# Activations left in PSUM, a router built from two Silu values, an earlier second batch, and ungated GpSimd subtractions

## The chip, the cores and the metric

One core of one Trainium2 chip. The metric is the device time of one execution in microseconds, lower is better.

## The reference, cut to what matters

Tokens x (2 batches of 256, width 128) attend to a context (2 x 512), then pass a mixing layer and a mixture of 8 experts of which each token takes 2:

```python
x = x + attention(layernorm(x), ctx, ctx)
h = layernorm(x); n = layer_norm(h, g1, be1)
x2 = h + n + (n @ mix_w + mix_b)
n2 = layer_norm(x2, g2, be2)
probs = softmax(n2 @ router_w)             # 512 tokens x 8 experts
combine = probs where among the top 2, else 0
hid = silu(n2 @ w1[e] + b1[e])             # per expert: 128 -> 512
y[e] = hid @ w2[e] + b2[e]
out = x + x2 + sum_e combine[:, e] * y[e]
```

## The kernel before, in words

The program is written per engine, with hand-placed semaphores; each engine runs its own list in order. T is 4 token tiles of 128, two per batch; E is 8 experts; FC is 4 chunks of 128 hidden units per expert, so there are NCH = 32 chunks. LAST = 28 is the first chunk of the last expert.

**Attention and norms** run first. GpSimd computes each inverse deviation with a power instruction, `rstd1_of(b)` (L293 to L295, 128x4) and `rstd2_of(b)` (L297 to L300, 128x2). VectorE makes x1 (`attended`, L538), `zb` (L584), `x2` (`make_x2`, L591), its statistics (L600), the normalised `u2` (`make_u2`, L604; in the trace it has the name qn) and, after TensorE turned it (`turn_u2`, L887), the high part `n2h` (L609) and the low part `n2l` (L615). ScalarE makes the full `n2T` (`turned_n2`, L414); for the second batch it reads the same bank as VectorE and so waits for `n2h_ready`. VectorE finishes `variances2(0)` of batch 0 before it takes up `attended(3)`.

**A float32 product is three passes** of a float32r product (`three_passes`, L907 to L914): high by high (L910), low by high (L911), high by low (L914). Each weight and each activation is therefore split: the high part is a rounding copy, the low part is a subtraction.

**The expert loop.** TensorE makes chunk n of the hidden layer in a PSUM bank (`hidden`, L935), the first EARLY = 6 chunks per batch half by half (`early_hidden`, L916), and after LAG = 6 chunks projects chunk n - 6 (`project`, L948) into the y bank of its expert. ScalarE runs `silu(n)` (L440 to L447) from the PSUM bank into the SBUF ring `hid` of H_BUFS = 4 (the trace calls it probs), and `high_part(n - 1)` (L449 to L453) into `hidh`. VectorE runs `low_part(n)` (L705 to L716): `hidl = hid - hidh`, both read from SBUF; for n below DVE_HIGH = 2 it also makes `hidh` (L709). The bank of chunk n is free once silu(n) has run: there are 4 ring banks and 3 more for chunks 4 to 6. Between its low parts VectorE has the router (after chunk 3), the turned weights (L703), the high parts of the weights of experts 4 to 7 (L475, L479), `weigh(e)` (L718 to L732) at chunk 4e + WEIGH_LAG, with WEIGH_LAG = 11, and `last_b2` (L734). The last expert is projected directly (`project_last`, L962) and the result written out.

**The router.** TensorE makes the logits (L903) after all early chunks of both batches; VectorE takes the negated maximum (L624); ScalarE does 4 Exp with sum (L438), after which its table is changed for Silu; project(0) waits for all 4. VectorE takes the top 8 (L684), marks them with match_replace (L692) and multiplies (L694, L698). The weights are turned on TensorE (L980), copied (L703), written to DRAM by SP (L236) and spread over all partitions (L239, 7 transfers); `weigh(e)` waits for its own.

**GpSimd** makes the low parts of the weights, `first_low` (L272 to L274) and `second_low` (L276 to L278). After `first_low(2)` and `second_low(1)` it waits for 4 low parts of VectorE (`hidl_ready`, FIRST_ALONE). It also adds the residuals (L283) and the weighted experts (L328). hidden(4e) waits for w1l of expert e, project(4e) for w2l.

TensorE runs products on zeros (`keep_warm`, L774) where it would stand idle in the first part.

Of the kernel before, what the change touches and what calls it, by code (L numbers as in the profile page):

```python
# [13 lines left out]
P = 128  # L14
# [5 lines left out]
def xattn_moe_kernel(nc: bass.Bass, x, ctx_kv, g1, be1, mix_w, mix_b, g2, be2, router_w, w1, b1, w2, b2, out):  # L20
# [14 lines left out]
    H_BANKS = 4  # L35
    H_BUFS = 4
# [15 lines left out]
    WARM_SECOND = 8  # L52
# [11 lines left out]
    with ExitStack() as stack:  # L64
# [3 lines left out]
        def sem(name):  # L68
# [76 lines left out]
        gate = sb("gate", [P, T, 2 * E])  # L145
        gate_rest = sb("gate_rest", [P, T, 2 * E])
# [38 lines left out]
        logit_ready, negtop_ready, gate_ready, pads_ready, weight_ready, weightT_tp, weightT_ready = (  # L185
            sem(n) for n in ("logit_ready", "negtop_ready", "gate_ready", "pads_ready", "weight_ready", "weightT_tp", "weightT_ready"))
# [15 lines left out]
        def chunk_ps(n):  # L202

            return more_hid_ps.get(n, hid_ps[n % H_BANKS])
# [41 lines left out]
        def _(pool):  # L246
# [46 lines left out]
            def rstd1_of(b):  # L293
                pool.wait_ge(var1_ready, 2 * (b + 1))
                nc.gpsimd.tensor_tensor(rstd1[:, norm1[b]], var_eps[:, norm1[b]], minus_half[:], ALU.pow).then_inc(rstd1_ready, 1)  # L295
# [7 lines left out]
            rstd1_of(0)  # L303
            rstd2_of(0)
            rstd1_of(1)
# [4 lines left out]


            pool.wait_ge(hidl_ready, FIRST_ALONE)
# [19 lines left out]
        def _(act):  # L332
# [77 lines left out]

            act.wait_ge(shift2_ready, 1)
            nc.scalar.activation(u2[:, 1], x2[:, 1], ACT.Identity, bias=shift2[:, 1:2], scale=rstd2[:, 1:2]).then_inc(u2_act, 1)

            def turned_n2(b):  # L414
                act.wait_ge(u2_tp, b + 1)
                if b > 0:
                    act.wait_ge(n2h_ready, b + 1)
                nc.scalar.activation(n2T[:, tok(b)], n2T_ps[b][:, 0:S], ACT.Identity, bias=const_cols[:, BE2],
                                     scale=const_cols[:, G2]).then_inc(n2T_ready, 1)
# [10 lines left out]
            second_high(3)  # L430
            turned_n2(1)
            shifted(2)
            shifted(3)

            act.wait_ge(pads_ready, 1)
            for i in range(T):
                act.wait_ge(negtop_ready, 1)
                nc.scalar.activation(gate[:, i, 0:E], logit_ps[:, i * E:(i + 1) * E], ACT.Exp, bias=negtop[:, i:i + 1],  # L438
                                     accum_out=gate_sum[:, i:i + 1]).then_inc(gate_ready, 1)

            def silu(n):
                act.wait_ge(hid_mm, n + 1)

                if n >= H_BUFS:
                    act.wait_ge(hidl_ready, n - H_BUFS + 1)
                nc.scalar.activation(hid[:, n % H_BUFS], chunk_ps(n)[:], ACT.Silu,  # L446
                                     bias=const_cols[:, n:n + 1]).then_inc(hid_ready, 1)  # L447

            def high_part(n):  # L449
                act.wait_ge(hid_ready, n + 1)  # L450
                if n >= H_BUFS:
                    act.wait_ge(hid_used, n - H_BUFS + 1)
                nc.scalar.copy(hidh[:, n % H_BUFS], hid[:, n % H_BUFS]).then_inc(hidh_ready, 1)  # L453

            for n in range(NCH):
                silu(n)
                if DVE_HIGH < n <= LAST:
                    high_part(n - 1)

        @block.vector  # L460
        def _(dve):
# [21 lines left out]
            nc.vector.memset(gate[:], -1.0).then_inc(pads_ready, 1)  # L483
            step(nc.vector.memset(wanted[:], -1.0))
# [105 lines left out]

            def make_x2(i):  # L591

                b, k = i // TB, i % TB
                dve.wait_ge(mix_ready, (b + 1) * TB)
                dve.wait_ge(zb_ready, i + 1)
                c = norm1[b].start + k
                nc.vector.scalar_tensor_tensor(out=x2[:, i], in0=mix_ps[b][:, k * D:(k + 1) * D], scalar=rstd1[:, c:c + 1],
                                               in1=zb[:, i], op0=ALU.mult, op1=ALU.add).then_inc(x2_ready, 1)
# [23 lines left out]
            def route_top():  # L622
                dve.wait_ge(logit_ready, 1)
                nc.vector.reduce_max(negtop[:], logit_ps[:, 0:T * E].rearrange("p (t e) -> p t e", e=E), AX_X,  # L624
                                     negate=True).then_inc(negtop_ready, 1)
# [24 lines left out]
            shift1_of(0)  # L650
            make_x2(0)
            make_x2(1)
            x2_stats(0)
# [3 lines left out]
            attended(3)  # L657
            x1_stats(3)
            aggregate(1)
            variances1(1)  # L660
# [3 lines left out]
            make_zb(2)  # L664
            make_zb(3)
            n2_high(0)
            make_x2(2)
            make_x2(3)
            n2_low(0)
            x2_stats(2)  # L670
            x2_stats(3)
            shift1_of(1)
            aggregate(1, second)
            variances2(1)
            make_u2(2)
# [5 lines left out]
            def route_largest():  # L681
                dve.wait_ge(gate_ready, T)
                for i in range(T):
                    step(nc.vector.max(top8[:, i], gate[:, i, 0:E]))  # L684
                settle()
                step(nc.vector.reciprocal(gate_rec[:], gate_sum[:]))
                step(nc.vector.tensor_copy(wanted[:, :, 0:TOP_K], top8[:, :, 0:TOP_K]))

            def route_pick():
                settle()  # L690
                for i in range(T):
                    step(nc.vector.match_replace(gate_rest[:, i], wanted[:, i], gate[:, i], 0.0))  # L692
                settle()
                step(nc.vector.tensor_tensor(picked[:], gate[:, :, 0:E], gate_rest[:, :, 0:E], ALU.subtract))  # L694

            def route_weights():
                settle()
# [7 lines left out]
            def low_part(n):  # L705

                if n < DVE_HIGH:
                    dve.wait_ge(hid_ready, n + 1)
                    nc.vector.tensor_copy(hidh[:, n], hid[:, n]).then_inc(first_hidh_ready, 1)  # L709
# [5 lines left out]
                nc.vector.tensor_tensor(hidl[:, n % H_BUFS], hid[:, n % H_BUFS], hidh[:, n % H_BUFS].bitcast(F32),  # L715
# [27 lines left out]
            for n in range(LAST):  # L743
                low_part(n)
                if n == ROUTE_AT:
                    route_largest()
                    route_pick()
                    route_weights()
                if n == ROUTE_TURNED_AT:
                    route_turned()  # L750
                if n % FC == 3 and n // FC + ACT_HIGH < E:
                    first_high(n // FC + ACT_HIGH)
                    if n // FC + ACT_HIGH < E - 1:
                        second_high(n // FC + ACT_HIGH)
# [18 lines left out]
        def _(pe):  # L773
            def keep_warm(products, spare=warm_ps):  # L774

                for _ in range(products):
                    nc.tensor.matmul(spare, zeros[:, 0:P], zeros[:, 0:spare.shape[1]], start=True, stop=True)  # L777
# [109 lines left out]
            def turn_u2(b):  # L887
                for k in range(TB):
# [6 lines left out]
                    if b == 0:  # L895
                        last = turn(n2h_ps[b], k, u2[:, i])
# [19 lines left out]
            def early_hidden(n, b):  # L916
# [10 lines left out]
                if b == 0 and n > 3:  # L927
                    pe.wait_ge(x2_ready, (n - 3) * TB)
# [5 lines left out]
            def hidden(n):  # L934

                e, w = n // FC, slice((n % FC) * P, (n % FC + 1) * P)
                if n in more_hid_ps:
# [9 lines left out]
            def project(n):  # L947
# [5 lines left out]
                if n == 0:  # L953

                    pe.wait_ge(gate_ready, T)
# [7 lines left out]
            def project_last(*chunks):  # L963
# [6 lines left out]
                for i in range(T):  # L970
                    for n in chunks:
                        last = nc.tensor.matmul(last_y_ps[i][:, 0:D], hid[:, n % H_BUFS, i * P:(i + 1) * P],  # L972
# [4 lines left out]
            def turn_weights():  # L977
                pe.wait_ge(weight_ready, 1)
                pe.wait_ge(hid_ready, EARLY + 1)
# [5 lines left out]
            for n in range(EARLY):  # L985
                early_hidden(n, 0)
            keep_warm(WARM_SECOND, warm_second_ps)
            turn_u2(1)
            keep_warm(2 * WARM_INPUTS, warm_second_ps)
            for n in range(EARLY):  # L990
                early_hidden(n, 1)
            logits()
            for n in range(EARLY, NCH):
# [3 lines left out]
                if n == EARLY + 3:  # L997
# [35 lines left out]
```

## Time and profile before

| | |
|---|---|
| median of 3 runs | 88.62 us (88.44 to 89.17) |
| the profiled execution: its own time | 88.48 us |
| its span | 86.4 us |
| its mean granted TensorE clock | 0.98 |

The span is from the first to the last instruction seen; 2.08 us of the time lie around it. Rows of the trace say when an instruction starts and how long it is busy, counted from the span's start.

### The profile page before, as it was taken

Reading aid. Unit: us, or ns where it says so; the run is one execution under the profiler, and the core shown is the slowest. Engines: PE = TensorE matmul, PEld = TensorE weight load, DVE = VectorE, ACT = ScalarE, POOL = GpSimd, SP = SyncE. Lnnn points to the kernel's source line nnn. Section 1 sums busy time; section 2 is a strip of 40 time slices with the busy share of each in tenths; the row PEclk is TensorE's granted clock in tenths of the full one; section 3 lists DMA queues with packets and bytes.
Section 4 is the critical chain, followed back from the end, with each engine's and each line's share of the span. In section 5 each row is a group of like instructions: output and inputs, shape, how many; then the busy total and the mean of one; then the engine's idle time right before and its main releaser. Section 6 shows DMA issues by size and latency. Waiting matters only on the chain.

```text
span 86.4 us, 1262 instructions
## 1 busy us (share of the span) xinstructions
PE 73.5 (85%) x366; PEld 54.1 (63%) x366; DVE 65.2 (75%) x156; ACT 52.8 (61%) x114; POOL 40.6 (47%) x42
## 2 busy tenths in 40 slices
PE   4997999964989694099969996999999997999970
PEld 2254469953479492077646664688787884888960
DVE  2595898689573400297999999998999999993580
ACT  4264988732590507999707774799964998682000
POOL 5258555423416600003999959000792394709200
PEclk9999999999999999958999999999999999999999
DMA  0868599998000000000000068910000000000004
GB/s 23 248 160 241 127 342 351 333 331 263 4 0 0 0 0 4 0 0 0 0 0 0 15 152 301 342 55 0 0 0 0 0 0 0 0 4 8 0 0 121
DMA packets 9234, 7.40 MB, mean 86 GB/s; under 512 B 696, under 2 KB 7308, under 8 KB 9228
## 3 DMA queue, kind: packets, MB, share of 16 engines
q1 hardware_dynamic: 8700, 7.06, 27.0%
q10 hardware_dynamic: 528, 0.26, 1.0%
q8 instruction: 3, 0.05, 0.3%
q14 instruction: 3, 0.02, 0.1%
HBM read 7.04 MB, written 0.28 MB: 85 GB/s over the span
## 4 chain that ended last, share of the span: by engine, by line
PE 42%; DVE 26%; POOL 10%; ACT 7%; issue 7%; DMA 3%; SPq 0%; DVEq 0%; ACTq 0%; POOLq 0%
PE bank L914 10%; DVE hidl L715 9%; PE bank L910 9%; PE bank L911 8%; PE bank L972 4%; PE bank L819 4%; DMA xs<-in_x_dram 3%; PE bank L781 3%; POOL pT L328 3%; POOL rstd L295 3%; ACT probs L446 2%; PE bank L842 2%; POOL w1l L274 2%; POOL rstd L261 2%; ACT hidh L453 1%
## 5 line engine op out<-in xcount | busy, mean ns | idle before, releaser
L715 DVE TENSOR_TENSOR hidl<-probs,hidh 128x512 fp32r<-128x512 f32 x28 | 29.1, 1077 | 0.8 <-ACT hidh L453 0.7
L446 ACT ACTIVATE probs<-bank,const_cols 128x512 f32<-128x512 f32 x32 | 21.9, 698 | 8.3 <-DVE hidl L715 7.9
L274 POOL TENSOR_TENSOR w1l<-w1s,w1h 128x512 fp32r<-128x512 f32 x8 | 11.7, 1467 | 14.8 <-DVE hidl L715 10.8
L453 ACT CAST hidh<-probs 128x512 fp32r<-128x512 f32 x26 | 16.2, 625 | 0.9 <-PE bank L914 0.9
L914 PE MATMUL bank<-n2l,w1h 128*128 128x512 f32 (+1 forms) x38 | 14.0, 370 | 1.2 <-DVE n2l L618 1.2
L910 PE MATMUL bank<-n2h,w1h 128*128 128x512 f32 (+1 forms) x38 | 14.2, 375 | 0.5 <-POOL w1l L274 0.5
L328 POOL TENSOR_TENSOR pT<-pT 128x512 f32<-128x512 f32 x5 | 7.9, 1573 | 13.9 <-DVE pT L726 13.7
L910 PE MATMUL bank<-hidh,w2h 128*128 128x512 f32 x28 | 11.5, 412 | 3.2 <-DVE hidh L709 3.2
L911 PE MATMUL bank<-n2h,w1l 128*128 128x512 f32 (+1 forms) x38 | 13.8, 364 | 0.0
L914 PE MATMUL bank<-hidl,w2h 128*128 128x512 f32 x28 | 12.1, 431 | 1.5 <-DVE hidl L715 1.4
L911 PE MATMUL bank<-hidh,w2l 128*128 128x512 f32 x28 | 11.3, 404 | 0.0
L278 POOL TENSOR_TENSOR w2l<-w2s,w2h 128x512 fp32r<-128x512 f32 x7 | 10.4, 1486 | 0.8 <-DVE w2h L479 0.8
L777 PE MATMUL bank<-zeros 128*128 128x512 bf16 (+1 forms) x31 | 8.2, 408 | 1.2 <-DVE zeros L481 1.2
L914 PEld LDWEIGHTS bank<-n2l,w1h 128*128 128x128 f32 x38 | 7.3, 191 | 2.7 <-DVE n2l L618 1.6
L910 PEld LDWEIGHTS bank<-n2h,w1h 128*128 128x128 f32 x38 | 7.3, 191 | 2.6 <-ACT probs L446 1.1
L914 PEld LDWEIGHTS bank<-hidl,w2h 128*128 128x128 f32 x28 | 5.3, 191 | 5.4 <-DVE hidl L715 4.6
L910 PEld LDWEIGHTS bank<-hidh,w2h 128*128 128x128 f32 x28 | 5.5, 196 | 4.9 <-issue 3.6
L911 PEld LDWEIGHTS bank<-n2h,w1l 128*128 128x128 f32 x38 | 7.3, 192 | 1.0
L911 PEld LDWEIGHTS bank<-hidh,w2l 128*128 128x128 f32 x28 | 5.5, 198 | 1.3
L726 DVE SCALAR_TENSOR_TENSOR pT<-bank,const_cols,weight_all 128x512 f32<-128x512 f32 x7 | 5.1, 741 | 1.4 <-PE bank L914 1.4
L777 PEld LDWEIGHTS bank<-zeros 128*128 128x128 bf16 x31 | 3.1, 110 | 3.4 <-issue 1.7
L842 PE MATMUL bank<-kv,pT 128*128 128x128 f32 x32 | 4.2, 275 | 0.0
(116 smaller groups left out, 107.4 us busy)
## 6 DMA issues: line engine op xcount, KB each, us to landing
w1s<-in_L_ffn_w_dram SPq DMA_DIRECT2D x8, 256.0 KB, 6.1
w2s<-in_L_ffn_w_dram SPq DMA_DIRECT2D x8, 256.0 KB, 6.1
weight_all<-weight_rows SPq DMA_DIRECT2D x7, 256.0 KB, 5.0
kv<-in_ctx_dram ACTq DMA_DIRECT2D x1, 256.0 KB, 2.9
xs<-in_x_dram SPq DMA_DIRECT2D x2, 128.0 KB, 3.0
kv<-in_ctx_dram SPq DMA_DIRECT2D x1, 256.0 KB, 3.5
out_dram<-result SPq DMA_DIRECT2D x2, 128.0 KB, 1.9
mixw<-in_L_ffn_mix_w_dram SPq DMA_DIRECT2D x1, 64.0 KB, 1.8
```

Source lines behind the costliest of these rows:

```text
L274: nc.gpsimd.tensor_tensor(w1l[:, e], w1s[:, e], w1h[:, e].bitcast(F32), ALU.subtract).then_inc(w1l_ready, 1)
L278: nc.gpsimd.tensor_tensor(w2l[:, e], w2s[:, e], w2h[:, e].bitcast(F32), ALU.subtract).then_inc(w2l_ready, 1)
L328: nc.gpsimd.tensor_tensor(acc, acc if e > 1 else y_part[:, 0], y_part[:, e % 2], ALU.add).then_inc(acc_ready, 1)
L446: nc.scalar.activation(hid[:, n % H_BUFS], chunk_ps(n)[:], ACT.Silu, bias=const_cols[:, n:n + 1]).then_inc(hid_ready, 1)
L453: nc.scalar.copy(hidh[:, n % H_BUFS], hid[:, n % H_BUFS]).then_inc(hidh_ready, 1)
L715: nc.vector.tensor_tensor(hidl[:, n % H_BUFS], hid[:, n % H_BUFS], hidh[:, n % H_BUFS].bitcast(F32), ALU.subtract).then_inc(hidl_ready, 1)
L726: nc.vector.scalar_tensor_tensor(out=y_part[:, e % 2], in0=y_ps[e % Y_BANKS][:], scalar=const_cols[:, bias:bias + 1], in1=weight_all[:, e] ...
L777: nc.tensor.matmul(spare, zeros[:, 0:P], zeros[:, 0:spare.shape[1]], start=True, stop=True)
L842: last = nc.tensor.matmul(attn_ps[i][:, 0:D], pT[:, i, j * P:(j + 1) * P], kv[:, i // TB, j], start=(j == 0), stop=(j == KC - 1))
L910: nc.tensor.matmul(ps, high, moving_high, start=start, stop=False)
L911: nc.tensor.matmul(ps, low, moving_high, start=False, stop=False)
L914: return nc.tensor.matmul(ps, high, moving_low, start=False, stop=stop)
```

## The change

- **Activations stay in PSUM.** silu(n) writes back to the bank that it read, for all chunks but the last expert's; the high and the low part read the bank. The bank is freed by the low part, no longer by silu. There are 5 ring banks in place of 4, the first 7 chunks have a bank each, and hidh and hidl have 8 buffers in place of 4.
- **Router.** exp(d) is computed as silu(d - 1) over silu(1 - d) up to a common factor, with d the logit less the maximum: one VectorE operation makes `below` = d - 1, two ScalarE operations make the Silu values, VectorE divides and multiplies. The top 8 are taken of `below`. The pieces stand after chunks 2, 3 and 4. No Exp is left after the attention, and the Silu table is loaded by a dummy operation after first_high(2). project(0) waits for `below` alone. The turned weights are read out after chunk 6.
- **Second batch moved up.** attended(3) and what follows it stand ahead of x2_stats(0) on VectorE, x2 of batch 1 ahead of u2(0). `rstd1_of` is two instructions of 128x2, and `rstd1_of(1)` stands ahead of `rstd2_of(0)`. n2h and n2T of batch 1 have a bank each, filled by a turn each, so the wait between them goes. EARLY is 5: turn_u2(1) stands after three early chunks of batch 0, the logits after two of batch 1.
- **GpSimd** no longer waits for VectorE's low parts before first_low(3).
- **ScalarE** does second_high(3), shifted(2) and shifted(3) after silu(4), (5) and (6); VectorE casts the later weights after chunks 5, 9, 13 and 17 in place of 3, 7, 11 and 15. WEIGH_LAG is 13.

```diff
-    H_BANKS = 4
-    H_BUFS = 4
+    H_BANKS = 5
+    H_BUFS = 8
...
-    WEIGH_LAG = 11
-    FIRST_ALONE = 4
-    ROUTE_AT = 3
-    ROUTE_TURNED_AT = 5
-    EARLY = 6
+    WEIGH_LAG = 13
+    ROUTE_AT = 2
+    ROUTE_TURNED_AT = 6
+    HIGH_AT = 5
+    EARLY = 5
+    MORE = 7
...
-    WARM_NORMS = 4
+    WARM_NORMS = 8
...
+        first_hid_ps = [bank[5], bank[7], bank[1], bank[6], bank[0], bank[3], bank[4]]
+        hid_ps, y_ps = [bank[5], bank[7], bank[1], bank[6], bank[4]], [bank[2], bank[0], bank[3]]
...
+        def activated(n):
+
+            return chunk_ps(n)[:] if n < LAST else hid[:, n % FC]
...
             rstd1_of(0)
+            rstd1_of(1)
             rstd2_of(0)
-            rstd1_of(1)
             rstd2_of(1)
...
-            pool.wait_ge(hidl_ready, FIRST_ALONE)
...
+            nc.scalar.activation(warm[:], warm[:], ACT.Silu)
+
             act.wait_ge(shift2_ready, 1)
...
+            def router_silu():
+
+                act.wait_ge(below_ready, 1)
+                nc.scalar.activation(silu_below[:], below[:, :, 0:E], ACT.Silu).then_inc(silu_ready, 1)
+                nc.scalar.activation(silu_above[:], below[:, :, 0:E], ACT.Silu, scale=-1.0).then_inc(silu_ready, 1)
...
-                if n >= H_BUFS:
-                    act.wait_ge(hidl_ready, n - H_BUFS + 1)
-                nc.scalar.activation(hid[:, n % H_BUFS], chunk_ps(n)[:], ACT.Silu,
+                nc.scalar.activation(activated(n), chunk_ps(n)[:], ACT.Silu,
                                      bias=const_cols[:, n:n + 1]).then_inc(hid_ready, 1)
...
-                nc.vector.tensor_tensor(hidl[:, n % H_BUFS], hid[:, n % H_BUFS], hidh[:, n % H_BUFS].bitcast(F32),
+                nc.vector.tensor_tensor(hidl[:, n % H_BUFS], activated(n), hidh[:, n % H_BUFS].bitcast(F32),
                                         ALU.subtract).then_inc(hidl_ready, 1)
...
+            def route_pick():
+                dve.wait_ge(silu_ready, 2)
+                step(nc.vector.reciprocal(above_rec[:], silu_above[:]))
+                settle()
+                step(nc.vector.tensor_tensor(gate[:], silu_below[:], above_rec[:], ALU.mult))
+                for i in range(T):
+                    step(nc.vector.match_replace(below_rest[:, i], wanted[:, i], below[:, i], 0.0))
...
                 if n == ROUTE_AT:
                     route_largest()
+                if n == ROUTE_AT + 1:
                     route_pick()
+                if n == ROUTE_AT + 2:
                     route_weights()
...
-                    pe.wait_ge(hid_ready, n - H_BANKS + 1)
+                    pe.wait_ge(hidl_ready, n - MORE + 1 if n < MORE + FC else n - H_BANKS + 1)
...
-                    pe.wait_ge(gate_ready, T)
+                    pe.wait_ge(below_ready, 1)
+                if n == FC:
+                    pe.wait_ge(hidl_ready, n + 1)
```

## Rows read from the trace of the kernel before

**Rows 1.** The page, 40 slices of 2.16 us: granted TensorE clock in tenths.
```profile
PEclk9999999999999999958999999999999999999999
```
**Rows 2.** Waits: who waited for whom, us in total, times, longest.
```profile
POOL w1l L274 <- DVE hidl L715: 10.8, 1, 10.8
ACT probs L446 <- DVE hidl L715: 7.9, 8, 2.7
PEld bank L914 <- DVE hidl L715: 4.6, 8, 1.1
PE bank L910 <- DVE hidh L709: 3.2, 1, 3.2
```
**Rows 3.** Windows of the expert loop (stretch, length, busy, clock).
```profile
36.70:40.00 3.30, 3.29 (x8) 2.51 (x9) 2.83 (x5) 3.30 (x7) 0.00 (x0) 0.54 0.00 0
72.40:79.60 7.20, 7.17 (x32) 5.85 (x33) 5.92 (x8) 4.65 (x8) 3.39 (x3) 1.00 0.01 3
79.60:86.40 6.80, 4.12 (x37) 3.88 (x35) 3.38 (x7) 0.00 (x0) 0.86 (x1) 1.00 0.13 39
```
**Rows 4.** Timeline, 15 to 36.5 us: start, busy, instruction, idle before it.
```profile
20.19 0.35 DVE L542 SCALAR_TENSOR_TENSOR x<-bank,probrec,xs 128x128 f32<-128x128 f32 x1
...
21.34 0.15 DVE L573 SCALAR_TENSOR_TENSOR shift<-meanvar,rstd 128x2 f32<-128x2 f32 x1
...
29.18 0.54 DVE L618 TENSOR_TENSOR n2l<-n2T,n2h 128x256 fp32r<-128x256 f32 x1 [0.76 <-ACT n2T L418]
...
29.78 0.39 PE L914 MATMUL bank<-n2l,w1h 128*128 128x256 f32 x1 [0.81 <-DVE n2l L618]
...
32.50 0.19 PEld L910 LDWEIGHTS bank<-n2h,w1h 128*128 128x128 f32 x1
...
34.12 1.28 ACT L446 ACT_TABLE_LOAD   x1
```
**Rows 5.** Groups by form on VectorE, ScalarE and GpSimd: count | busy, mean ns.
```profile
L715 DVE TENSOR_TENSOR hidl<-probs,hidh 128x512 fp32r<-128x512 f32 x28 | 29.1, 1077 | 0.8 <-ACT hidh L453 0.7
...
L521 DVE COPY kTs<-bank 128x512 f32<-128x512 f32 x1 | 0.7, 692 | 0.9 <-PE bank L781 0.9
L764 DVE TENSOR_TENSOR resid_acc<-bank,resid 128x512 f32<-128x512 f32 x1 | 0.7, 691 | 0.8 <-PE bank L781 0.8
L536 DVE RECIPROCAL probrec<-probsum 128x1 f32<-128x1 f32 x4 | 0.6, 152 | 0.0
...
L686 DVE RECIPROCAL gate_rec<-gate_sum 128x4 f32<-128x4 f32 x1 | 0.2, 178 | 0.0
...
L446 ACT ACTIVATE probs<-bank,const_cols 128x512 f32<-128x512 f32 x32 | 21.9, 698 | 8.3 <-DVE hidl L715 7.9 <-PE bank L914 0.2
L453 ACT CAST hidh<-probs 128x512 fp32r<-128x512 f32 x26 | 16.2, 625 | 0.9 <-PE bank L914 0.9
...
L347 ACT COPY kTs<-bank 128x512 f32<-128x512 f32 x1 | 0.6, 587 | 0.4 <-PE bank L781 0.4
...
L295 POOL TENSOR_TENSOR rstd<-var_eps,minus_half 128x4 f32<-128x4 f32 x2 | 2.1, 1073 | 0.6 <-DVE var_eps L563 0.6
...
L299 POOL TENSOR_TENSOR rstd<-var_eps,minus_half 128x2 f32<-128x2 f32 x2 | 1.4, 702 | 5.4 <-DVE var_eps L568 5.4
```
**Rows 6.** The tile weight_all: its transfers.
```profile
DMA to landing us min/median/max: 3.4/5.0/5.5
```
**Rows 7.** Timeline of the loop and the tail: VectorE with and without GpSimd beside it.
```profile
43.20 0.72 DVE L475 CAST w1h<-w1s 128x512 fp32r<-128x512 f32 x1
...
47.20 3.28 DVE L715 TENSOR_TENSOR hidl<-probs,hidh 128x512 fp32r<-128x512 f32 x2
...
57.01 1.88 DVE L715 TENSOR_TENSOR hidl<-probs,hidh 128x512 fp32r<-128x512 f32 x3
...
77.74 2.72 POOL L328 TENSOR_TENSOR pT<-pT 128x512 f32<-128x512 f32 x2 [2.50 <-DVE pT L726]
...
79.68 0.75 DVE L726 SCALAR_TENSOR_TENSOR pT<-bank,const_cols,weight_all 128x512 f32<-128x512 f32 x1 [1.36 <-PE bank L914]
```

More of the change, by code:

```diff
@@ L293, in rstd1_of @@
             def rstd1_of(b):
-                pool.wait_ge(var1_ready, 2 * (b + 1))
-                nc.gpsimd.tensor_tensor(rstd1[:, norm1[b]], var_eps[:, norm1[b]], minus_half[:], ALU.pow).then_inc(rstd1_ready, 1)
+                c = norm1[b]
+                for half in (slice(c.start + TB, c.stop), slice(c.start, c.start + TB)):
+                    pool.wait_ge(var1_ready, 2 * (b + 1))
+                    nc.gpsimd.tensor_tensor(rstd1[:, half], var_eps[:, half], minus_half[:, 0:TB], ALU.pow).then_inc(rstd1_ready, 1)
             def rstd2_of(b):
@@ L452, in high_part @@
                     act.wait_ge(hid_used, n - H_BUFS + 1)
-                nc.scalar.copy(hidh[:, n % H_BUFS], hid[:, n % H_BUFS]).then_inc(hidh_ready, 1)
+                nc.scalar.copy(hidh[:, n % H_BUFS], activated(n)).then_inc(hidh_ready, 1)
             for n in range(NCH):
                 silu(n)
+                if n == DVE_HIGH:
+                    router_silu()
                 if DVE_HIGH < n <= LAST:
                     high_part(n - 1)
+                if n == 4:
+                    second_high(3)
+                if n == 5:
+                    shifted(2)
+                if n == 6:
+                    shifted(3)
         @block.vector
@@ L622, in route_top @@
             def route_top():
+                logits = logit_ps[:, 0:T * E].rearrange("p (t e) -> p t e", e=E)
                 dve.wait_ge(logit_ready, 1)
-                nc.vector.reduce_max(negtop[:], logit_ps[:, 0:T * E].rearrange("p (t e) -> p t e", e=E), AX_X,
-                                     negate=True).then_inc(negtop_ready, 1)
+                step(nc.vector.reduce_max(negtop[:], logits, AX_X, negate=True))
+                settle()
+                nc.vector.scalar_tensor_tensor(out=below[:, :, 0:E], in0=logits, scalar=-1.0,
+                                               in1=negtop[:].unsqueeze(2).broadcast_to([P, T, E]),
+                                               op0=ALU.add, op1=ALU.add).then_inc(below_ready, 1)
             row_max(0)
@@ L649, in _ @@
             make_zb(1)
-            shift1_of(0)
             make_x2(0)
             make_x2(1)
+            attended(3)
+            x1_stats(3)
+            aggregate(1)
+            variances1(1)
+            shift1_of(0)
             x2_stats(0)
@@ L656, in _ @@
             variances2(0)
[L657 to L660, printed above, removed]
+            make_zb(2)
+            make_zb(3)
+            make_x2(2)
+            make_x2(3)
             dve.wait_ge(rstd2_ready, 1)
@@ L681, in route_largest, with route_weights @@
             def route_largest():
-                dve.wait_ge(gate_ready, T)
+                dve.wait_ge(below_ready, 1)
                 for i in range(T):
-                    step(nc.vector.max(top8[:, i], gate[:, i, 0:E]))
+                    step(nc.vector.max(top8[:, i], below[:, i, 0:E]))
+                settle()
+                step(nc.vector.tensor_copy(wanted[:, :, 0:TOP_K], top8[:, :, 0:TOP_K]))
+            def route_pick():
+                dve.wait_ge(silu_ready, 2)
+                step(nc.vector.reciprocal(above_rec[:], silu_above[:]))
+                settle()
+                step(nc.vector.tensor_tensor(gate[:], silu_below[:], above_rec[:], ALU.mult))
+                for i in range(T):
+                    step(nc.vector.match_replace(below_rest[:, i], wanted[:, i], below[:, i], 0.0))
+            def route_weights():
+                settle()
+                step(nc.vector.tensor_reduce(gate_sum[:], gate[:], AX_X, ALU.add))
+                step(nc.vector.scalar_tensor_tensor(out=picked[:], in0=below_rest[:, :, 0:E], scalar=0.0, in1=gate[:],
+                                                    op0=ALU.is_equal, op1=ALU.mult))
                 settle()
                 step(nc.vector.reciprocal(gate_rec[:], gate_sum[:]))
[L687 to L696, printed above, removed]
                 settle()
@@ L773, in _, with keep_warm @@
         def _(pe):
-            def keep_warm(products, spare=warm_ps):
+            def keep_warm(products):
                 for _ in range(products):
-                    nc.tensor.matmul(spare, zeros[:, 0:P], zeros[:, 0:spare.shape[1]], start=True, stop=True)
+                    nc.tensor.matmul(warm_ps[:], zeros[:, 0:P], zeros[:], start=True, stop=True)
             def turn(dst, n, src):
@@ L894, in turn_u2 @@
                     last = turn(n2T_ps[b], k, u2[:, i])
-                    if b == 0:
-                        last = turn(n2h_ps[b], k, u2[:, i])
+                    last = turn(n2h_ps[b], k, u2[:, i])
                 last.then_inc(u2_tp, 1)
@@ L984, in _ @@
             keep_warm(WARM_INPUTS)
-            for n in range(EARLY):
+            for n in range(3):
                 early_hidden(n, 0)
-            keep_warm(WARM_SECOND, warm_second_ps)
             turn_u2(1)
-            keep_warm(2 * WARM_INPUTS, warm_second_ps)
-            for n in range(EARLY):
+            for n in range(3, EARLY):
+                early_hidden(n, 0)
+            for n in range(2):
                 early_hidden(n, 1)
             logits()
+            for n in range(2, EARLY):
+                early_hidden(n, 1)
             for n in range(EARLY, NCH):
@@ L996, in _ @@
                     project(n - LAG)
-                if n == EARLY + 3:
+                if n == LAG + 4:
                     turn_weights()
```

75 lines of the change are left out of this document (32 added, 43 removed).

## The prediction

> **What bounds the kernel now.** I read the granted clock and the page first, then the waits, then windows and the timeline of the expert loop, and last the groups by form. The profiled execution took 88.48 us: a span of 86.4 and 2.08 around it; the median of the runs is 88.62, 0.14 more. The sum below is made against 88.48.
>
> The loop from hidden(6) to project(27) runs from 32.50 [rows 4] to 79.6 (there the last stretch of the windows begins, 6.8 us, the tail) [rows 3]. How fast could it be? In its last undisturbed stretch 10 units (a hidden or a project, three passes each) take 7.0 of the 7.2 us that TensorE is busy, so a unit costs 0.70. From hidden(6) there are 26 + 28 = 54 units, 37.7 us; the stretch is 47.1. So 9.4 us are lost in the loop. The waits say where: 3.2 ahead of the first project, for hidh of chunk 0 [rows 2], which comes behind the Exps, a table load of 1.28 at 34.12 [rows 4] and silu(0). Right after it the clock is 0.54 of full, its lower level (1.2 GHz), for 3.3 us [rows 1, 3]: some 10 passes at about 0.42 in place of 0.23, 1.9 us. The remaining 4.3 are waits for hidl: 4.6 on weight loads, and 7.9 on ScalarE, whose ring of 4 is held by the same subtraction [rows 2]. So in this part VectorE is the bound, and the reason is one row: hidl takes 1.08 on average [rows 5], but three in a row take 1.88, 0.62 each, where GpSimd is idle, and two take 3.28, 1.64 each, while GpSimd subtracts [rows 7].
>
> **The change part by part.**
>
> *Activations in PSUM.* hidl then has one operand in PSUM and one in SBUF. A tensor_tensor of that kind and size took 0.69 [rows 5]. The row for what GpSimd does to it is the multiplication of L726: it reads PSUM and SBUF, and took 0.75 at 79.68 in the middle of GpSimd's additions (77.74, 2.72 long) [rows 7]. So I take 0.69, or 0.64 from start to start, with or without GpSimd; the other end is 1.64. VectorE per expert then has 4 x 0.64 for hidl, 0.8 to 1.4 for two casts and 0.75 for weigh, 4.1 to 4.7 us, against 8 units x 0.70 = 5.6 on TensorE. It is no longer the bound. ScalarE keeps silu 0.70 and the cast 0.63 [rows 5], 1.1 a chunk with their overlap, against 1.4. No row shows ScalarE writing PSUM, nor reading and writing one bank. A copy of 512 columns out of PSUM took 0.59, one within SBUF 0.63 [rows 5]; below, I take -0.04 for the cast; above, half rate for a silu, +0.43 (its 512 columns once more, at the 0.84 ns a column that the 0.70 leaves after some 0.27 of fixed time). I take 1.1, the nearest rows. The price of the edit: hidh of chunks 0 and 1 on VectorE, as copies out of PSUM, take 0.69 [rows 5] where they took 0.42.
>
> *The front.* attended(3) started at 20.19 [rows 4] though its matmuls were done at about 18.6. Now it follows x2(1): 19.1, 1.05 earlier. Batch 0 pays. Ahead of its statistics stand attended(3), x1_stats(3), aggregate and variances (1.24 together), and on GpSimd two power instructions of 0.70 in place of one of 1.07 [rows 5], both ahead of rstd2_of(0). GpSimd: 20.45, 21.2, 21.9, 22.6. So shift2, at 21.34 before [rows 4], comes at 22.6, and the first turn, n2h(0) and n2l(0) move by the same 1.25; the third pass of chunk 0 starts at 25.55. With three half chunks TensorE is at 26.6; turn_u2(1), now four turns, 0.7; n2h(1) and n2T(1) side by side 27.35 to 27.9; n2l(1) 27.95 to 28.45 (before 29.18, behind n2T that had waited [rows 4]). The third pass of batch 1 starts at 28.5 where it was 29.78 [rows 4]: 1.28 earlier. Behind it: two half chunks, logits 0.95 (done at 30.2), three half chunks; in all 0.35 less than before, as EARLY is 5. hidden(5) starts at 31.1 and hidden(6) at 31.8, against 32.5: 0.7 gained. The moved table load of 1.28 runs on ScalarE from about 20.95 to 22.2, while it waits for shift2 (22.75): free, with 0.5 to spare. If the cover is gone it delays batch 0 by what is over.
>
> In the notes this cost is larger: the Trainium skill, ScalarE: Activation LUTs, section What ACT_TABLE_LOAD costs, puts 1.38 us of drain beside 1.28 of load, 2.66 in all. By that figure u2(1) would be 0.7 late and the estimate 81.1. In this trace the load at 34.12 ends at 35.40 and silu(0) starts at 35.42, so no drain is seen after it.
>
> *The router and the first project.* silu(0) can start at 29.0 and needs no table. `below` is ready at 30.75 (maximum 0.19, then one operation of 32 columns, 0.25), hidh(0) at 31.4. TensorE reaches project(0) at 32.5 to 32.7: the 3.2 us wait and the slow clock behind it go. What is late next is VectorE: hidden(7) to (10) need low parts 0 to 3, but hidden(11) takes the bank of chunk 6 and so needs low part 6. I count from 30.75: hidh and hidl of chunks 0 and 1, 0.69 + 3 x 0.65 = 2.65 (33.4); low 2, 0.65; the top 8 and the copy, 0.5 (34.6); low 3, 0.65; route_pick: the reciprocal of 32 columns is not in the trace; 1 column took 0.152 and 4 took 0.178 [rows 5], so 0.42 in a line (ends 0.2 and 0.7); multiply 0.25, four match_replace 0.6: 1.3 (36.6); low 4, 0.65; route_weights, four short operations with two waits, 0.8 (38.1); low 5, 0.65; the casts of expert 4, 0.72 and 0.68 with GpSimd beside them [rows 7], 1.3 from start to start, or 0.8 without (40.0); low 6, 0.65: 40.7. ScalarE's casts are ready before each of these. TensorE gets there at 31.1 + 11 units x 0.70 + 0.2 for turn_weights = 39.0. So a new wait of 1.7 us at hidden(11). With every item at its low end it is 0.7, at its high end 2.8.
>
> *GpSimd, the weights' path.* first_low(3) and second_low(2) run at once at about 28.6 to 31 instead of after a 10.8 us wait [rows 2]; residual(2) and (3) wait for shifted(2) and (3), to 37.4, then second_low(3) comes, then expert 4 at 39.7. hidden(24) needs w1l of expert 6: some 56, against 59 on TensorE; hidden(28) has it 2.5 early (before, 0.5 late). The turned weights are copied at 40.9, not 47.0; with 2 us to DRAM and up to 5.5 to land [rows 6] the first is there by 48.4, and weigh(0) after chunk 13 comes at 48.3: no cost; nor do the y banks wait, as weigh is done some 2 us ahead of the project that needs its bank.
>
> *Sum.* Restart at 40.7; hidden(11) to (31) and project(5) to (27) are 44 units, 30.7 us: 71.4. The tail is unchanged, for its last weigh still hangs on project(27): 6.8. Span 78.2, time 80.3, and with the 0.14 to the median 80.4. Against 79.6 as the end of the loop that is 8.2 gained: 5.1 by the first project and the clock, 4.3 by the subtractions, 0.7 by the front, less 1.9 by the new wait and the turn.
>
> **The rivals.**
>
> *The new wait costs the clock too.* An idle of 3.2 us stood ahead of the low level [rows 1 to 3]; waits of 0.5 to 1 us in the loop had full clock. One of 1.7 lies between. If it falls, 10 passes cost 1.9: 82.3; with VectorE's items at their high end 83.4.
>
> *The contention stays* because an operand in SBUF is enough for it. For: L726 is one row against GpSimd additions. Against: 0.75 is no more than its mates take. Then the 4.1 us of hidl waits stay: 84.5.
>
> *The other side: ScalarE becomes the bound.* Its place is the pair silu and cast, each chunk, both in the bank that it reads. From silu(0) at 29.0 it has 28 pairs, 4 silus (2.8) and 1.8 of router, cast and shifts; silu(31) must end 1.4 ahead of the loop's end. If a pair takes c, the loop ends at 35.0 + 28c: no gain at c = 1.6. With silu alone at half rate c is 1.53, the loop ends at 77.8: 86.8. With both at half rate, c = 1.95, 89.6: 98.5, slower. Against it: 32 silus read PSUM beside TensorE's writes in 0.70.
>
> **How the numbers follow.** The forecast with its bounds (79.2 to 81.6) 0.61; no wait at hidden(11), below 79.2, 0.06; the clock or a long router, to 83.8, 0.18; contention 0.08; silu at half rate 0.02; near nothing 0.02; slower 0.03. The range 78.6 to 83.8 leaves out 0.15 to 0.17. Faster by over 1% 0.95, within 1% 0.02, slower 0.03; 1% is about what a measurement of this kernel can tell from no change.
>
> **What would show it.** hidl at 0.69 with GpSimd beside it; its mean near 0.7, not 1.08. No idle over 0.5 us ahead of project(0); hidden(5) at 31.1; the clock full throughout. A wait of 0.7 to 2.8 at hidden(11), released by hidl, and none over 0.3 behind it until the tail. ScalarE's silu at 0.65 to 0.75. Wrong would be: a pair on ScalarE over 1.4, hidl over 1, or a wait for spread_in or w1l that holds TensorE.

## The result, and the profile after

The changed kernel takes 79.8 us in the median of 4 runs (79.53 to 80.3), against 88.59 for the kernel before beside it; the ratio is 0.901, with a 95% interval of 0.895 to 0.906. The profiled execution took 79.53: a span of 77.5 and 2.0 around it. The ratios here, and those of the experiments, leave out runs that a second, slower condition of the chip disturbed; medians may still hold some of them.

Waits of the kernel after (who waited for whom: us in total, times, longest), which answer to [rows 2]:
```profile
DVE hidl L735 <- ACT hidh L454: 6.7, 12, 0.7
ACT bank L447 <- PE bank L935: 5.5, 18, 1.7
...
PE bank L931 <- DVE hidl L735: 1.0, 1, 1.0
```
The direction has turned. VectorE and ScalarE now wait for work, where they had been waited for; TensorE has one wait of 1.0 for a low part left in the loop.

Windows of the expert loop after, against [rows 3]:
```profile
32.00:38.20 6.20, 6.20 (x28) 4.99 (x27) 6.03 (x26) 6.20 (x14) 1.82 (x3) 1.00 0.00 0
38.20:39.80 1.60, 0.62 (x4) 0.17 (x2) 1.60 (x4) 1.60 (x5) 1.24 (x2) 1.00 0.00 0
39.80:70.30 30.50, 30.47 (x131) 24.66 (x132) 21.14 (x37) 24.31 (x42) 14.76 (x12) 1.00 0.20 62
```
TensorE is busy without a gap, but for the second stretch, and the clock is full throughout. That stretch holds the new wait, ahead of hidden(11): 1.0 us by its row, some 1.2 if it is counted from where the passes ahead of it leave off by their starts.

Groups by form after, against [rows 5]:
```profile
L735 DVE TENSOR_TENSOR hidl<-bank,hidh 128x512 fp32r<-128x512 f32 x28 | 19.0, 685 | 6.9 <-ACT hidh L454 6.7
...
L628 DVE TENSOR_TENSOR n2l<-n2T,n2h 128x256 fp32r<-128x256 f32 x2 | 1.5, 760 | 0.2
...
L704 DVE RECIPROCAL above_rec<-silu_above 128x32 f32<-128x32 f32 x1 | 0.3, 343 | 0.0
...
L447 ACT ACTIVATE bank<-bank,const_cols 128x512 f32<-128x512 f32 x28 | 18.9, 677 | 5.5 <-PE bank L935 5.5
L454 ACT CAST hidh<-bank 128x512 fp32r<-128x512 f32 x26 | 15.9, 611 | 0.0
```
hidl went from 1077 to 685 ns. silu that writes to its own bank takes 677 ns, a little less than into SBUF.

The timeline after, from the second batch to the restart at hidden(11), against [rows 4]:
```profile
20.85 1.28 ACT L418 ACT_TABLE_LOAD   x1
...
26.76 1.27 POOL L286 TENSOR_TENSOR w2l<-w2s,w2h 128x512 fp32r<-128x512 f32 x1
...
27.22 1.10 DVE L628 TENSOR_TENSOR n2l<-n2T,n2h 128x256 fp32r<-128x256 f32 x1
...
28.37 0.39 PE L935 MATMUL bank<-n2l,w1h 128*128 128x256 f32 x1 [0.72 <-DVE n2l L628]
...
30.16 0.19 DVE L637 SCALAR_TENSOR_TENSOR below<-bank,negtop 128x32 f32<-128x32 f32 x1
...
32.27 0.40 PE L931 MATMUL bank<-hidh,w2h 128*128 128x512 f32 x1
...
37.48 1.35 DVE L484 CAST w1h<-w1s 128x512 fp32r<-128x512 f32 x1
...
38.76 0.41 DVE L488 CAST w2h<-w2s 128x512 fp32r<-128x512 f32 x1
...
39.10 0.68 DVE L735 TENSOR_TENSOR hidl<-bank,hidh 128x512 fp32r<-128x512 f32 x1
...
39.83 0.50 PE L931 MATMUL bank<-n2h,w1h 128*128 128x512 f32 x1 [1.01 <-DVE hidl L735]
```
project(0) starts at 32.27 with no wait ahead of it. Before, its row was:
```profile
36.71 0.77 PE L910 MATMUL bank<-hidh,w2h 128*128 128x512 f32 x1 [3.25 <-DVE hidh L709]
```
The restart after the new wait is at 39.83, behind the casts at 37.48 and 38.76 and low part 6 at 39.10. In the chain of waits after, the tail begins here:
```profile
70.76 1.78 PE bank L995 x16
```
It was 79.6 before. The tail is 6.7 us in both.

### The profile page after: what moved, and what is told of

It is laid out like the page before. It is cut to its first block, busy times and chain, and to the rows that moved or that the text cites. A ratio compares the mean times of both kernels' runs of the same rounds, so it can differ in the third digit from the quotient of the medians.

```text
span 77.5 us, 1204 instructions
## 1 busy us (share of the span) xinstructions
PE 69.9 (90%) x355; PEld 53.1 (68%) x355; DVE 55.1 (71%) x160; ACT 52.2 (67%) x109; POOL 37.0 (48%) x44
## 4 chain that ended last, share of the span: by engine, by line
PE 62%; DVE 23%; DMA 4%; POOL 3%; issue 3%; ACT 1%; SPq 1%; DVEq 0%; POOLq 0%
PE bank L935 15%; PE bank L931 14%; PE bank L932 14%; DVE hidl L735 6%; PE bank L803 5%; PE bank L995 5%; PE bank L841 4%; DMA xs<-in_x_dram 4%; PE bank L864 3%; POOL rstd L269 2%; DVE w1h L484 2%; DVE hidh L729 2%; DVE zb L597 1%; POOL kvs L274 1%; DVE n2l L628 1%
## 5 line engine op out<-in xcount | busy, mean ns | idle before, releaser
L735 DVE TENSOR_TENSOR hidl<-bank,hidh 128x512 fp32r<-128x512 f32 x28 | 19.0, 685 | 6.9 <-ACT hidh L454 6.7
L447 ACT ACTIVATE bank<-bank,const_cols 128x512 f32<-128x512 f32 x28 | 18.9, 677 | 5.5 <-PE bank L935 5.5
L454 ACT CAST hidh<-bank 128x512 fp32r<-128x512 f32 x26 | 15.9, 611 | 0.0
L335 POOL TENSOR_TENSOR pT<-pT 128x512 f32<-128x512 f32 x5 | 6.5, 1306 | 14.7 <-DVE pT L746 14.6
L282 POOL TENSOR_TENSOR w1l<-w1s,w1h 128x512 fp32r<-128x512 f32 x8 | 10.7, 1340 | 4.0 <-DVE w1h L484 2.1
L935 PE MATMUL bank<-hidl,w2h 128*128 128x512 f32 x28 | 11.1, 395 | 0.0
L931 PE MATMUL bank<-hidh,w2h 128*128 128x512 f32 x28 | 11.0, 394 | 0.0
L286 POOL TENSOR_TENSOR w2l<-w2s,w2h 128x512 fp32r<-128x512 f32 x7 | 9.0, 1286 | 0.8 <-DVE w2h L488 0.8
L799 PE MATMUL bank<-zeros 128*128 128x512 bf16 x21 | 7.0, 479 | 1.2 <-DVE zeros L490 1.2
L799 PEld LDWEIGHTS bank<-zeros 128*128 128x128 bf16 x21 | 2.2, 115 | 3.7 <-issue 1.7
```

Source lines behind the costliest of these rows:

```text
L282: nc.gpsimd.tensor_tensor(w1l[:, e], w1s[:, e], w1h[:, e].bitcast(F32), ALU.subtract).then_inc(w1l_ready, 1)
L286: nc.gpsimd.tensor_tensor(w2l[:, e], w2s[:, e], w2h[:, e].bitcast(F32), ALU.subtract).then_inc(w2l_ready, 1)
L335: nc.gpsimd.tensor_tensor(acc, acc if e > 1 else y_part[:, 0], y_part[:, e % 2], ALU.add).then_inc(acc_ready, 1)
L447: nc.scalar.activation(activated(n), chunk_ps(n)[:], ACT.Silu, bias=const_cols[:, n:n + 1]).then_inc(hid_ready, 1)
L454: nc.scalar.copy(hidh[:, n % H_BUFS], activated(n)).then_inc(hidh_ready, 1)
L735: nc.vector.tensor_tensor(hidl[:, n % H_BUFS], activated(n), hidh[:, n % H_BUFS].bitcast(F32), ALU.subtract).then_inc(hidl_ready, 1)
```

## The experiments

Five kernels start from the kernel before and add parts of the change, five start from the changed one and undo or worsen a part, and two go past it. Ratios are to the kernel before (about 88.5 us).

**sbuf_acts, and its control six_bufs.** The changed kernel with the activations in an SBUF ring; for room, hidh and hidl have 6 buffers. six_bufs has the 6 buffers alone.
```diff
-    H_BUFS = 8
+    H_BUFS = 6
...
-            return chunk_ps(n)[:] if n < LAST else hid[:, n % FC]
+            return ring[:, n % H_BANKS] if n < LAST else hid[:, n % FC]
...
+                if H_BANKS <= n < LAST:
+                    act.wait_ge(hidl_ready, n - H_BANKS + 1)
```


> The changed kernel with the activations of chunks 0 to 27 in an SBUF ring of 5 in place of the PSUM bank (hidh and hidl have 6 buffers in place of 8, for room). The theory that an operand in PSUM is what frees VectorE from GpSimd: hidl takes 0.68 alone but over 1.1 beside GpSimd's subtractions, from chunk 6 on; the wait at hidden(11) grows and waits of 0.2 to 1 follow until about 47 us; 81 to 83.5 us. The rival, that the gain in the loop came from the banks, buffers and order: hidl stays at 0.7 or the longer ones are hidden, 79.6 to 80.3 us.

> The changed kernel with 6 buffers for hidh and hidl in place of 8, as in sbuf_acts: the control for it. Theory: 79.6 to 80.2, so that what sbuf_acts lost is of the operand's place. The rival, that the missing buffers cost sbuf_acts its time: 81 or more.

Measured: 83.58 us, ratio 0.931 (0.909 to 0.953), 0.1 above the range expected; the control 79.53, ratio 0.895 (0.890 to 0.901), 0.1 below its own. In sbuf_acts, by form and in the timeline:
```profile
L738 DVE TENSOR_TENSOR hidl<-ring,hidh 128x512 fp32r<-128x512 f32 x28 | 28.0, 1027 | 1.7 <-ACT hidh L457 1.5
```
```profile
45.70 4.07 DVE L738 TENSOR_TENSOR hidl<-ring,hidh 128x512 fp32r<-128x512 f32 x3
...
46.88 1.74 POOL L287 TENSOR_TENSOR w2l<-w2s,w2h 128x512 fp32r<-128x512 f32 x1
```
The same instruction, the same count, only its first operand moved to SBUF: 1027 ns against 685, three in 4.07 us beside GpSimd's subtractions, one of which is itself stretched from 1.30 to 1.74. So the operand's place is what makes the two engines block each other, and in the changed kernel it is worth some 3 us (0.931 less 0.895; by the two intervals 1 to 5). The buffers are worth nothing. On TensorE the loss did not come as the several small waits that were expected, but as one wait and the clock:
```profile
42.26 0.50 PE L934 MATMUL bank<-n2h,w1h 128*128 128x512 f32 x1 [2.72 <-DVE hidl L738]
```
```profile
40.00:48.00 8.00, 5.74 (x18) 4.34 (x19) 8.00 (x11) 4.65 (x9) 5.55 (x4) 0.79 0.28 91
```
The wait at hidden(11) is 2.72 in place of 1.01. From 43.65 seven passes take 3.0 us in place of 1.6, the granted clock at its lower level. So nearly half of the 3 us is paid through the clock.

**hold_first.** The changed kernel with project(0) held back.
```diff
                     pe.wait_ge(below_ready, 1)
+                    pe.wait_ge(hidl_ready, 5)
```


> The changed kernel, project(0) held until 5 low parts are done. TensorE then idles some 4.0 us ahead of project(0), from 32.3 to 36.4; the wait of 1.2 at hidden(11) goes. The theory that an idle of over 3 us costs the clock as well: granted clock about half for some 3 us after it, 1.9 us more, in all 79.8 + 4.1 - 1.2 + 1.9 = 84.6. The rival, that the clock fell for another reason: full clock, 82.7.

Measured: 84.25 us, ratio 0.946 (0.937 to 0.954). Its windows:
```profile
32.00:36.50 4.50, 0.38 (x2) 0.01 (x1) 4.36 (x23) 4.50 (x10) 0.45 (x1) 1.00 0.00 0
36.50:40.00 3.50, 3.48 (x8) 2.76 (x9) 2.55 (x5) 0.71 (x2) 2.87 (x3) 0.51 0.00 0
40.00:50.00 10.00, 10.00 (x45) 8.03 (x44) 5.25 (x10) 8.05 (x15) 4.15 (x4) 1.00 0.18 46
```
After 4.1 us of idle the granted clock is 0.51, the lower level, for 3.5 us, as before the change [rows 3]. The wait ahead of the first project and the clock behind it are one item, and its price was foreseen within 0.4 us; full clock, the rival, would have been 82.7.

**ungated_alone.** The kernel before without GpSimd's wait.
```diff
-            pool.wait_ge(hidl_ready, FIRST_ALONE)
```


> The kernel before without GpSimd's wait for 4 low parts. GpSimd does first_low(3), second_low(2) and the residuals at 29.5 to 34, while VectorE waits for its first chunk, so that less is left beside hidl and the router at 40 to 46: theory 86 to 87.5. The rival, that the gate is needed in that kernel since the subtractions delay n2l and the router: 88.6 or more.

Measured: 85.84 us, ratio 0.961 (0.946 to 0.977). GpSimd in it:
```profile
29.55 1.46 POOL L274 TENSOR_TENSOR w1l<-w1s,w1h 128x512 fp32r<-128x512 f32 x1
30.98 1.27 POOL L278 TENSOR_TENSOR w2l<-w2s,w2h 128x512 fp32r<-128x512 f32 x1
32.22 1.69 POOL L283 TENSOR_TENSOR resid<-x1s,x 128x128 f32<-128x128 f32 x4
33.88 1.25 POOL L278 TENSOR_TENSOR w2l<-w2s,w2h 128x512 fp32r<-128x512 f32 x1
```
All of this runs while VectorE waits for the logits and for its first chunk, and none is left beside the router at 40 to 42. One deleted wait gives 3.4 us of the 8.8 (2.0 to 4.8 by its interval), somewhat more than expected. TensorE's waits for hidl are all but gone, with the activations still in SBUF. The same two stretches before, and then in ungated_alone, where the 0.90 is the end of the lower clock behind the first project:
```profile
40.00:46.00 6.00, 5.22 (x22) 3.62 (x21) 5.86 (x21) 3.27 (x7) 5.75 (x7) 1.00 0.00 0
46.00:54.00 8.00, 7.19 (x28) 4.62 (x27) 8.00 (x8) 5.32 (x10) 7.04 (x5) 1.00 0.42 126
```
```profile
40.00:46.00 6.00, 6.00 (x26) 4.74 (x25) 5.86 (x21) 4.20 (x8) 3.12 (x2) 0.90 0.00 0
46.00:54.00 8.00, 8.00 (x36) 6.48 (x35) 7.75 (x13) 7.49 (x14) 4.33 (x2) 1.00 0.47 163
```

**psum_alone, psum_8bufs, psum_banks, psum_banks_ungated.** The kernel before with the activations in PSUM, in four steps. The first (in it project(4), project(8) and the turned weights wait for low parts too), the second (8 buffers, and waits for the right low part), the third (the banks of the changed kernel); the fourth is the third without GpSimd's wait:
```diff
-                nc.scalar.activation(hid[:, n % H_BUFS], chunk_ps(n)[:], ACT.Silu,
+                nc.scalar.activation(activated(n), chunk_ps(n)[:], ACT.Silu,
...
-                    pe.wait_ge(hid_ready, n - H_BANKS + 1)
+                    pe.wait_ge(hidl_ready, n - H_BANKS + 1)
...
-    ROUTE_TURNED_AT = 5
+    ROUTE_TURNED_AT = 6
```
```diff
-    H_BUFS = 4
+    H_BUFS = 8
...
-                    pe.wait_ge(hidl_ready, n - H_BANKS + 1)
+                    pe.wait_ge(hidl_ready, {7: 4, 8: 1, 9: 2, 10: 3}.get(n, n - H_BANKS + 1))
```
```diff
-    H_BANKS = 4
+    H_BANKS = 5
...
-            return more_hid_ps.get(n, hid_ps[n % H_BANKS])
+            return first_hid_ps[n] if n < MORE else hid_ps[(n - MORE) % H_BANKS]
```


> The kernel before with only the activations left in PSUM (4 ring banks, freed by the low part; the turned weights are read after chunk 6). By the prediction's sum the 4.3 us of waits for hidl go and the wait ahead of the first project and its slow clock stay: 84.3, within 83.8 to 85.5. The rival, that 4 banks held until the low part are too few: new waits of hidden(n) for hidl of 0.3 or more a chunk, 86 or more.

> psum_alone with two things mended: 8 buffers for hidh and hidl in place of 4, and hidden(7) to hidden(10) wait only for the low part of the chunk whose bank they take. Theory: in psum_alone ScalarE's cast waited for project(n - 4) and TensorE for hidl, in a ring; with both mended, the waits for hidl go and the first wait and its slow clock stay, 84 to 85.5 us. The rival, that 4 banks held until the low part are the trouble: a wait for hidl ahead of nearly each hidden(n) stays, 87 or more.

> psum_8bufs with the changed kernel's banks: 5 ring banks, the first 7 chunks with a bank each, so that hidden(7) takes the bank of chunk 0 and not of chunk 3. In psum_8bufs TensorE stood still for 1.6 at hidden(7), for low part 3, and stayed at the lower clock for longer. Theory: that wait goes, the first one (3.5) and some 2 us of slow clock stay, 84.5 to 86.5. The rival, that the activations in PSUM bring nothing in the kernel before whatever the banks: 88 or more.

> psum_banks without GpSimd's wait for 4 low parts. If the gate and the operand's place act on the same 4.3 us of waits, the gate is worth little once the activations are in PSUM (alone it was worth 3): 84 to 86, within 1 us of psum_banks. The rival, that they add: 2 us or more below it.

Measured: psum_alone 94.41 us, ratio 1.046 (1.029 to 1.064); psum_8bufs 89.6, ratio 1.000 (0.994 to 1.006); psum_banks 89.05, ratio 0.992 (0.984 to 1.000); psum_banks_ungated 86.01, ratio 0.972 (0.966 to 0.977). The first three expectations missed, all on the slow side, at the times that their rivals had named. psum_banks, its windows and then its timeline:
```profile
44.00:50.00 6.00, 3.81 (x11) 3.01 (x12) 5.55 (x10) 1.74 (x4) 5.64 (x6) 0.72 0.04 12
50.00:60.00 10.00, 10.00 (x45) 8.08 (x44) 6.43 (x13) 8.33 (x15) 1.27 (x2) 1.00 0.58 179
60.00:72.00 12.00, 12.00 (x53) 9.70 (x52) 9.47 (x16) 10.27 (x18) 7.59 (x6) 1.00 0.00 0
```
```profile
42.94 0.72 DVE L478 CAST w1h<-w1s 128x512 fp32r<-128x512 f32 x1
43.58 0.67 DVE L482 CAST w2h<-w2s 128x512 fp32r<-128x512 f32 x1
44.17 1.87 DVE L718 TENSOR_TENSOR hidl<-bank,hidh 128x512 fp32r<-128x512 f32 x3
```
```profile
46.20 0.27 PE L985 MATMUL bank<-ident,weight 128*32 128x128 f32 x1 [2.97 <-DVE hidl L718]
46.22 0.52 PE L913 MATMUL bank<-n2h,w1h 128*128 128x512 f32 x1
46.54 0.62 PE L914 MATMUL bank<-n2h,w1l 128*128 128x512 f32 x1
```
From 50 us on TensorE has no gap: the subtractions no longer hold it. But the router in one piece and two casts, 4.3 us from 39.84, stand between low parts 3 and 4. With the activations in PSUM a bank comes free only behind VectorE, so this lump reaches TensorE: 3.0 us of waiting (here at the turned weights, which wait for low part 6 in this kernel), and passes at 0.43 us behind it, the lower clock once more. What the steady part gains, this gives back. Part of the lump is GpSimd's doing, for not only hidl suffers beside it: here a copy of 8 columns takes 0.99 and the two casts 0.72 and 0.67, in psum_banks_ungated 0.14, 0.42 and 0.42. There the lump is 2.4 us long (40.94 to 43.32), TensorE waits 0.6 for it and the clock stays full. In psum_alone 4 buffers for hidh added a second ring: ScalarE's cast waited for TensorE 15.9 us in all. The fourth expectation held at most in its time (86.01, at the end of the range): the gate is worth 1.8 us here (0.992 less 0.972), not under 1, and with these intervals the 2 us of the rival are not ruled out. The result is that of ungated_alone: 0.972 against 0.961, with intervals that overlap. So once the gate is gone, no run shows a gain by the PSUM activations in the kernel before.

**no_preload and old_order.** The changed kernel without the dummy Silu; and with the batches in the order of before on VectorE and GpSimd.
```diff
-            nc.scalar.activation(warm[:], warm[:], ACT.Silu)
```


> The changed kernel without the dummy Silu. The table is then loaded ahead of silu(0), where ScalarE stands idle from 27.1 to 28.8. Theory: the load of 1.28 fits, 79.5 to 79.9, no difference. The rival, that it starts only when chunk 0 is there or takes the 2.66 us that the Trainium skill (ScalarE: Activation LUTs, What ACT_TABLE_LOAD costs) gives for a switch: 80.5 or more.

Measured: 79.52 us, ratio 0.898 (0.893 to 0.902). ScalarE in it:
```profile
27.05 1.28 ACT L446 ACT_TABLE_LOAD   x1
28.71 1.24 ACT L446 ACTIVATE bank<-bank,const_cols 128x512 f32<-128x512 f32 x2 [0.38 <-PE bank L934]
```
The load fits ahead of the first chunk; the dummy is worth nothing. Three loads were seen in these kernels and each takes 1.28 with the next operation of the engine, where work is at hand, right behind it (20.85 to 22.13, next at 22.14).
```diff
             rstd1_of(0)
+            rstd2_of(0)
             rstd1_of(1)
-            rstd2_of(0)
...
-            attended(3)
-            x1_stats(3)
-            aggregate(1)
-            variances1(1)
             shift1_of(0)
             x2_stats(0)
...
             variances2(0)
-            make_zb(2)
-            make_zb(3)
-            make_x2(2)
-            make_x2(3)
+            attended(3)
+            x1_stats(3)
+            aggregate(1)
+            variances1(1)
```


> The changed kernel with the order of the two batches as before on VectorE and GpSimd (variances2(0) ahead of attended(3), rstd2_of(0) ahead of rstd1_of(1)). Theory: batch 0 is 1.2 earlier, n2l of batch 1 is back at 29.2 or so, its third pass at 29.3 to 29.8 in place of 28.37, and all behind it 0.9 to 1.4 later: 80.5 to 81.3. The rival, that the earlier batch 0 makes up for it: 79.8.

Measured: 81.63 us, 0.3 above the range expected, ratio 0.922 (0.914 to 0.930), which is 0.02 above that of the changed kernel, or 1.9 us; the profiled execution took 80.92. In its timeline the third pass of batch 1 is at 29.75, 1.38 later, and the span is 78.9, 1.4 longer: what the second batch lost here, the kernel lost.

**casts_later and both: past the change.**
```diff
-    HIGH_AT = 5
+    HIGH_AT = 7
```


> The changed kernel with VectorE's casts of the weights of experts 4 to 7 after chunks 7, 11, 15 and 19 in place of 5, 9, 13 and 17. The wait ahead of hidden(11) is for low part 6, behind two casts of 1.6 us; low part 6 can then follow hidh(6) at about 37.8, and the wait shrinks from 1.0 to about 0.1: 78.6 to 78.9 us. The rival, that hidden(12) or w1l of expert 4 takes its place: 79.3 to 79.8.

```diff
             first_low(2)
+            pool.wait_ge(n2l_ready, B)
             second_low(1)
```


> casts_later, and GpSimd's second_low(1) held until n2l of the second batch is done. In the changed kernel that n2l took 1.10 beside second_low(1) where 0.41 to 0.54 was seen; the third pass of batch 1 comes 0.6 earlier. Theory: 0.5 us below casts_later, 78.1 to 78.4. The rival, that first_low(3) and second_low(2), 1 us later, delay a project: no gain.

Measured: casts_later 78.19 us, ratio 0.880 (0.874 to 0.885); both 77.67 us, ratio 0.875 (0.870 to 0.880). Each is 0.4 below the range expected, their difference of 0.5 is as expected. In part this is the starting point: 79.8 was taken, and the profiled execution of the changed kernel took 79.53. The spans, 77.5, 76.3 and 75.4, go down by 1.2 and 0.9. The timeline of both:
```profile
27.10 0.43 DVE L629 TENSOR_TENSOR n2l<-n2T,n2h 128x256 fp32r<-128x256 f32 x1
...
37.01 0.69 DVE L736 TENSOR_TENSOR hidl<-bank,hidh 128x512 fp32r<-128x512 f32 x1 [0.23 <-ACT hidh L455]
```
```profile
37.76 0.27 PE L1004 MATMUL bank<-ident,weight 128*32 128x128 f32 x1
37.78 0.48 PE L932 MATMUL bank<-n2h,w1h 128*128 128x512 f32 x1
```
The wait at hidden(11) is gone, since low part 6 only waits for its cast; and n2l takes 0.43 in place of 1.10, as GpSimd stands idle beside it. The span is 75.4, 2.1 shorter than that of the changed kernel.

## Why the prediction was right, and where it was not

80.4 was forecast and 79.8 measured, within the range of 78.6 to 83.8. Its own steps:

*The bound.* VectorE held by GpSimd: shown, by sbuf_acts against six_bufs and by ungated_alone. The price per subtraction, 0.69, was right. Not all of the 4.3 us were waits for hidl: this row of the kernel before, ahead of hidden(28), is a wait for GpSimd's w1l of the last expert.
```profile
72.42 0.47 PE L910 MATMUL bank<-n2h,w1h 128*128 128x512 f32 x1 [0.46 <-POOL w1l L274]
```

*The front.* The third pass of batch 1 was forecast at 28.5 and came at 28.37, but by luck: two errors stood against each other. The third pass of chunk 0 came at 24.98, not 25.55, and turn_u2(1) at 25.81, not 26.6. shift2 had come as counted (22.61), so these 0.6 us lie behind it. Before, the first turn stood behind TensorE's products on zeros, 1.06 behind VectorE's u2 operation at 21.41 (the first two rows). In the changed kernel it came 0.40 behind that operation, at 22.69, and waited only for it (the third row).
```profile
21.61 1.03 PE L777 MATMUL bank<-zeros 128*128 128x512 bf16 x4
22.47 0.60 PE L781 MATMUL bank<-ident,qn 128*128 128x128 f32 x4
...
23.09 0.70 PE L803 MATMUL bank<-ident,qn 128*128 128x128 f32 x4 [0.51 <-DVE qn L616]
```
And n2l(1) took 1.10, not 0.5. That is the term that was mis-sized: both its operands are in SBUF and second_low(1) ran beside it, which is the case of [rows 7], priced there for hidl and not here. The run both shows what it cost, some 0.5 us.

*The router.* `below` was ready at 30.35 (forecast 30.75); from there to the end of low part 6 it took 9.4 us (forecast 9.95), as the reciprocal took 0.34 and four match_replace with their neighbours less than counted. Against that, the two casts took 1.6 from start to start, not 1.3: that of w1 was held to 1.35 by GpSimd, above the 0.72 of its row. The wait at hidden(11), forecast at 1.7, was 1.0 by its row and 1.2 by the starts; that it hangs on the two casts, casts_later shows.

*The loop and the tail.* From the restart to the tail 30.93 us, forecast 30.7; tail 6.7, forecast 6.8. The 0.6 us by which the forecast was high are those of the restart, 39.83 in place of 40.7, less 0.2 in the loop.

*The clock.* It did not fall at the new wait: its mean was 0.996 or more in all four executions. That an idle of 4.1 costs it, hold_first shows, and sbuf_acts that one of 2.7 at this very place does. So the rival of a clock lost to the new wait was real, and only a longer wait away.

*The table.* Free, as forecast, and with a load in the idle time of 27 to 28.7 it would have been free without the dummy. The 2.66 us of the Trainium skill (ScalarE: Activation LUTs, What ACT_TABLE_LOAD costs) are not seen in any of the three places: the 1.28 for the load itself agree, the 1.38 of drain beside it do not show, and the estimate of 81.1 that rested on them fell.

*The account of the gain fell.* The sum said 4.3 us by the subtractions, as though the PSUM activations alone would bring them. In the kernel before they bring 0 to 0.8 (psum_8bufs, psum_banks), and lifting GpSimd's gate brings 3.4 by itself. The parts don't add: 0.7 and 3.4 alone are 2.5 together. In the changed kernel only the wait at hidden(11) is left of them, and the PSUM activations are worth some 3 us (sbuf_acts). A bank that is free only behind VectorE makes a long lump on VectorE a wait of TensorE: psum_banks shows it, with 3.0 us behind a lump of 4.3 and 0.6 behind one of 2.4. That the pieces of the router between the low parts, and a router that doesn't wait for four Exps and a table load, are what lets the PSUM activations pay, is argued from this; no run changes the router alone, and none puts the gate back into the changed kernel. The nearest measure for the router is hold_first: 4.5 us for a first project that comes 4.2 later.

## What to carry to other kernels

When a buffer's release is moved from one engine to another, look for the longest stretch of other work on the new one: it becomes the wait. Cut that stretch before the release is moved, or move both together; a change of this kind can't be judged by its parts alone. And where two engines block each other, price every instruction that it can reach beside the other engine: the small subtraction ahead of the loop, and the casts and copies within SBUF too.

## What the runs showed of the hardware

- ScalarE can run in place in a PSUM bank at full rate: 677 ns for 512 columns with TensorE writing other banks, against 689 into SBUF.
- A VectorE subtraction with one operand in PSUM is not slowed by GpSimd (685 ns in the mean of 28); with both in SBUF it takes 1027, and one of 256 columns went from 0.43 to 1.10. Casts within SBUF are held as well: 512 columns took 0.41 alone and 1.35 at 37.48, beside a GpSimd subtraction.
- ScalarE's operations seem to stretch when they come back to back (silu 0.66 with idle ahead of it, 0.77 at 39.70), but from start to start a pair of silu and cast takes 1.05 to 1.06 at 32.27 as at 38.65: the starts are what to count, not the lengths.
- Idle of 1.0 us by its row left TensorE's clock at its upper level; with 2.7, 3.0 and 4.1 us (sbuf_acts, psum_banks, hold_first) 7 or 8 passes of 0.43 in place of 0.23 followed, the lower level.
